# The second cross-attention of a four-layer block, rebuilt: transposed scores, two heads on the upper and lower rows of the array

## The reference, cut to the part that changes

x is 4 x 512 tokens of 128, the context 4 x 77 rows of 128; 16 heads of 64, handled as 8 pairs.

## Time and profile before

| what | value |
|---|---|
| time, median of 3 runs | 2264.32 us (2255.6 to 2265.94) |
| span of the profiled execution | 2258.9 us |
| PE busy | 2010.4 us (89%) |
| PEld (weight loads) busy | 1675.8 us (74%) |
| DVE busy | 1351.4 us (60%) |
| ACT busy | 1041.2 us (46%) |
| POOL busy | 736.8 us (33%) |

### The profile page before, as it was taken

One profiled execution on the slowest core, in us unless ns is written; L12 is line 12 of the kernel. 1 busy time (PEld: TensorE's weight loads), 2 busy tenths in 40 slices (PEclk: granted clock), 3 DMA queues, 4 the chain that ended last, 5 costly groups with the idle time before them and its releaser, 6 DMA issues. The chain is left out here.

```text
span 2258.9 us, 42627 instructions
## 1 busy us (share of the span) xinstructions
PE 2010.4 (89%) x14661; PEld 1675.8 (74%) x14661; DVE 1351.4 (60%) x3497; ACT 1041.2 (46%) x1949; POOL 736.8 (33%) x721
## 2 busy tenths in 40 slices
PE   4969999599999999999997899968869999969798
PEld 2548999488888888888886688844546889947697
DVE  5764111676767667676767544449869974547533
ACT  3544434376767667676775322224520030035443
POOL 4330110465556556565655011122321222012110
PEclk9988999699999999999998899979979999979799
DMA  1000000100000000000000000000000000000000
GB/s 34 1 20 10 19 19 10 46 1 2 1 2 1 2 2 1 2 1 2 1 1 20 1 19 18 19 17 1 0 25 21 24 30 15 0 20 1 10 23 29
DMA packets 15773, 26.65 MB, mean 12 GB/s; under 512 B 2725, under 2 KB 9410, under 8 KB 15375
## 3 DMA queue, kind: packets, MB, share of 16 engines
q1 hardware_dynamic: 15630, 24.63, 3.5%
HBM read 23.57 MB, written 1.05 MB: 11 GB/s over the span
## 5 line engine op out<-in xcount | busy, mean ns | idle before, releaser
L1251 POOL TENSOR_TENSOR sb_L_prob<-sb_L_prob,sb_L_rsums 128x589 f32<-128x589 f32 x258 | 301.2, 1167 | 309.2 <-DVE sb_L_rsums L1523 308.3
L1461 ACT ACTIVATE sb_L_probT<-banks 118x640 f32<-118x640 f32 x256 | 180.7, 706 | 192.8 <-PE banks L1338 191.5
L1433 ACT ACTIVATE sb_L_prob<-banks,sb_L_low,sb_L_qinv 128x592 f32<-128x592 f32 x258 | 217.2, 842 | 23.2 <-DVE sb_L_low L1518 22.3
L1517 DVE TENSOR_REDUCE sb_L_top<-banks 128x1 f32<-128x592 f32 x259 | 200.6, 774 | 8.9
L1338 PE MATMUL banks<-sb_ident,sb_L_prob 128*118 128x128 f32 x1280 | 184.9, 276 | 18.3 <-issue 18.3
L1338 PEld LDWEIGHTS banks<-sb_ident,sb_L_prob 128*118 128x118 f32 x1280 | 151.5, 141 | 46.2 <-issue 36.9
L86 PE MATMUL banks<-sb_L_kT_high,sb_L_q_low 128*128 128x296 f32 x518 | 179.1, 346 | 0.9 <-ACT sb_L_prob L1433 0.9
L1346 PE MATMUL banks<-sb_L_probT,sb_L_v 118*64 118x128 f32 x2580 | 174.1, 283 | 0.0
L350 POOL TENSOR_TENSOR sb_L_prob<-sb_L_prob,sb_L_rsum 128x616 f32<-128x616 f32 (+1 forms) x96 | 98.2, 1045 | 225.8 <-DVE sb_L_rsum L566 225.8
L1523 DVE RECIPROCAL sb_L_rsums<-sb_L_sums 128x1 f32<-128x1 f32 x258 | 41.9, 163 | 201.7 <-ACT sb_L_prob L1433 201.7
L1346 PEld LDWEIGHTS banks<-sb_L_probT,sb_L_v 118*64 118x64 f32 x2580 | 142.4, 140 | 23.1 <-ACT sb_L_probT L1461 15.8
(11 more groups left out here) (436 smaller groups left out, 4967.2 us busy)
## 6 DMA issues: line engine op xcount, KB each, us to landing
sb_L2f_w<-L2f_w SPq DMA_DIRECT2D x12, 256.0 KB, 2.6
sb_L2f_w<-L2f_w SPq DMA_DIRECT2D x4, 768.0 KB, 4.4
sb_L1f_w<-L1f_gu SPq DMA_DIRECT2D x8, 336.0 KB, 3.0
sb_L0f_w<-L0f_w SPq DMA_DIRECT2D x8, 259.0 KB, 2.7
sb_L0f_w<-L0f_w SPq DMA_DIRECT2D x8, 256.0 KB, 2.9
sb_L_w_all<-L_w SPq DMA_DIRECT2D x1, 1536.0 KB, 7.2
sb_L1f_w<-L1f_dn SPq DMA_DIRECT2D x8, 168.0 KB, 3.0
sb_L3f_w<-L3f_w SPq DMA_DIRECT2D x9, 129.0 KB, 2.1
```

The costliest lines, as they stand in the source:

```text
L1251: pool.tensor_tensor(x, x, rsums[:, s % RING:s % RING + 1].broadcast_to([P, NK]), ALU.mult).then_inc(normed, 1)
L1433: act.activation(prob[:, i].rearrange("p (a k) -> p a k", a=2), S[s % 2], ACT.Exp, bias=low[:, i:i + 1], scale=qinv[:, w, s:s + 1], accum_ ...
L1461: act.activation(probT[:, s % RING].rearrange("k b t -> k (b t)"), PT[:, 0:KB * P], ACT.Copy).then_inc(turn_read, 1)
L1517: step(dve.tensor_reduce(top[:, i:i + 1], S[s % 2], AX.XY, ALU.max), base)
```

```diff
+    KL, Q, NKL, NQL, V4, SUM, Y, MT, KC, NKC, VC = range(11)
+    BY_DVE = (KL, Q, Y, MT, KC)
+    PROLOGUE = [(KC, 0), (VC, 2), (NKC, 1), (KL, 7), (Q, 6), (NKL, 3), (NQL, 0), (V4, 1), (KL, 2), (Q, 7), (NKL, 6), (NQL, 3), (MT, 7)]
+    EXTRA = (KC, NKC, VC, None)
+    LOOPED = [kind for j in range(LOOP) for kind in (KL, NKL, Q, SUM, NQL, V4, EXTRA[j % BATCH], Y, MT) if kind is not None]
+    STARTS = [sum(9 - (i % BATCH == BATCH - 1) for i in range(j)) for j in range(LOOP + 1)]
+    AHEAD_EXPS, AHEAD_ADDS, AHEAD_PV = 6, 4, 5
...
+                def part_keys(turn, b, w, base=0):
+                    pool.wait_ge(k_scaled, turn + 1)
+                    step(pool.tensor_tensor(k_high[:, b, :], k_raw[:, w, :], c.one[:].broadcast_to([P, SEQ]), ALU.mult), base)
+                    pool.tensor_tensor(k_low[:, b, :], k_raw[:, w, :], k_high[:, b, :], ALU.subtract).then_inc(k_ready, 1)
...
+                def add(turn, w, k):
+                    pool.wait_ge(exped, turn * CHUNKS + k + 1 + AHEAD_EXPS)
+                    sums = total[:, w]
+                    if k == 1:
+                        pool.tensor_tensor(sums, probT[:, 0], probT[:, 1], ALU.add).then_inc(added, 1)
                     else:
+                        rows = slice(0, KEYS if k == TPB else P)
+                        pool.wait_ge(added, turn * TPB + k - 1 + AHEAD_ADDS)
+                        pool.tensor_tensor(sums[rows], sums[rows], probT[rows, k], ALU.add).then_inc(added, 1)
...
+                        add(turn, w, 1)
+                        add(turn, w, 2)
+                        part_keys(turn + 2, (b + 2) % BATCH, w, g * LINKS)
+                        add(turn, w, 3)
+                        if b == 2:
+                            part_context(g * 2 + j // BATCH + 1, (j // BATCH + 1) % 2, g * LINKS)
+                        add(turn, w, 4)
...
+                def halves(out, ones_of, moving):
+                    for h in range(2):
+                        last = pe.matmul(out[HEAD[h]], ones_of(h), moving(h), start=True, stop=True)
+                    return last
...
+                def bound(turn, b, u, k, first=False):
+                    if k == 0:
+                        pe.wait_ge(k_ready, turn + 1)
+                        pe.wait_ge(q_ready, turn + 1)
+                    if not (first and k == 0):
+                        pe.wait_ge(bound_read, turn * CHUNKS + k)
+                    if k < TPB:
+                        for h in range(2):
+                            last = pe.matmul(ps[:, 4 + h, :], q_high[HEAD[h], b, k * P:(k + 1) * P], k_high[HEAD[h], b, :], start=True, stop=True)
+                    else:
+                        for h in range(2):
+                            pe.matmul(ps[:, 4 + h, 0:TPB * CTX].rearrange("p (t k) -> p t k", t=TPB), ones[HEAD[h], :],
+                                      bcast(barred[HEAD[h], b, :], [TPB, None]), start=True, stop=False)
+                        for t in range(TPB):
+                            for h in range(2):
+                                last = pe.matmul(ps[:, 4 + h, t * CTX:(t + 1) * CTX], q_high[HEAD[h], b, t * P:(t + 1) * P], kc_high[HEAD[h], u, b, :],
+                                                 start=False, stop=t == TPB - 1)
...
+                def scores(turn, j, b, u, w, k, lead_read=None):
+                    n = turn * CHUNKS + k
+                    pe.wait_ge(exped, n - 1 + AHEAD_EXPS)
+                    slot = (j * CHUNKS + k) % 2 * 2
+                    if k < TPB:
+                        rows = P
+                        high, low = (x[:, b, k * P:(k + 1) * P] for x in (k_high, k_low))
+                    else:
+                        rows = KEYS
+                        high, low = (x[:, u, b, 0:KEYS] for x in (kc_high, kc_low))
+                    at = [ps[0:rows, slot + h, :] for h in range(2)]
+                    for h in range(2):
+                        pe.matmul(at[h], low[HEAD[h]], q_high[HEAD[h], b, :], start=True, stop=False)
+                    for h in range(2):
+                        pe.matmul(at[h], high[HEAD[h]], q_low[HEAD[h], b, :], start=False, stop=False)
+                    for h in range(2):
+                        pe.matmul(at[h], high[HEAD[h]], q_high[HEAD[h], b, :], start=False, stop=False)
+                    if k == 0:
+                        pe.wait_ge(dve_read, lead_read)
+                    for h in range(2):
+                        last = pe.matmul(at[h], ones[HEAD[h], 0:rows], lead[HEAD[h], w, :], start=False, stop=True)
...
+                def product(turn, b, u, w, k):
+                    n = turn * CHUNKS + k
+                    pe.wait_ge(exped, n + 1 + AHEAD_EXPS)
+                    if k == 0:
+                        pe.wait_ge(mixed_ready, turn + 1)
+                    for h in range(2):
+                        if k < TPB:
+                            last = pe.matmul(O[HEAD[h]], v[:, w, k, HEAD[h]], probT[:, k, h, :], start=(k == 0), stop=False)
+                        else:
+                            last = pe.matmul(O[HEAD[h]], vc[:, u, b, HEAD[h]], probT[0:KEYS, k, h, :], start=False, stop=True)
+                    last.then_inc(pv_done, 1)
...
+                        scores(turn, j, b, u, w, 0, reads_before(g, j, KL, True))
+                        bound_next(0)
+                        product_last(2)
+                        beside(KL, 2)
+                        scores(turn, j, b, u, w, 1)
+                        bound_next(1)
+                        beside(NKL, 2)
+                        product_last(3)
+                        beside(Q, 2)
+                        scores(turn, j, b, u, w, 2)
+                        bound_next(2)
+                        beside(SUM, -1)
+                        product_last(4)
+                        beside(NQL, 2)
+                        scores(turn, j, b, u, w, 3)
+                        bound_next(3)
+                        if b == BATCH - 1:
+                            pe.wait_ge(kc_ready, pair + 2)
+                        bound_next(4)
+                        beside(V4, 1)
+                        product(turn, b, u, w, 0)
+                        if b == 0:
+                            pe.wait_ge(w_moved, (pair + 1) * 32)
+                            beside_pair(KC)
+                        elif b == 1:
+                            beside_pair(NKC)
+                        elif b == 2:
+                            beside_pair(VC)
+                        scores(turn, j, b, u, w, 4)
+                        beside(Y, -1)
+                        product(turn, b, u, w, 1)
+                        beside(MT, 1)
...
+                def invert(at, inv, ready, reads):
+                    act.wait_ge(side_done, at + 1)
+                    act.activation(inv, side(at)[:, 0:inv.shape[1]], ACT.Ln, scale=1.0 / D, bias=tiny[:]).then_inc(act_read, 1)
+                    act.wait_ge(act_read, reads)
+                    act.activation(inv, inv, ACT.Exp, scale=-0.5).then_inc(ready, 1)
...
+                def exps(turn, j, b, k):
+                    n = turn * CHUNKS + k
+                    slot = (j * CHUNKS + k) % 2 * 2
+                    rows = slice(0, P if k < TPB else KEYS)
+                    act.wait_ge(scored, n + 1)
+                    act.wait_ge(pv_done, n - CHUNKS + 1 + AHEAD_PV)
+                    act.wait_ge(added, (turn - 1) * TPB + max(k, 1) + AHEAD_ADDS)
+                    if k < TPB:
+                        act.activation(probT[:, k], ps[:, slot:slot + 2, :], ACT.Exp).then_inc(exped, 1)
...
+                        exps(turn, j, b, 0)
+                        act.wait_ge(dve_read, reads_before(g, j, KL, True) + 1)
+                        act.activation(k_sq[:], k_raw[:, w, :], ACT.Square).then_inc(k_squared, 1)
+                        exps(turn, j, b, 1)
+                        act.wait_ge(k_scaled, turn + 2)
+                        invert(at(NKL), k_inv[:], k_inv_ready, reads(NKL))
+                        square_queries(at(Q))
+                        exps(turn, j, b, 2)
+                        invert_sum(at(SUM), reads(SUM))
+                        act.wait_ge(q_ready, turn + 2)
+                        invert(at(NQL), q_inv[:], q_inv_ready, reads(NQL))
+                        exps(turn, j, b, 3)
+                        take_v(at(V4), 1 - w)
+                        if b == 1:
+                            invert(at(NKC), kc_inv[:], kc_inv_ready, reads(NKC))
+                        if b == 2:
+                            take_vc(at(VC), 1 - u)
+                        exps(turn, j, b, 4)
+                        if b == 0:
+                            square_context(reads_before(g, j, KC, True) + 1)
...
+                def read_bound(turn, k, base):
+                    dve.wait_ge(bound_done, turn * CHUNKS + k + 1)
+                    if k < TPB:
+                        ins = dve.tensor_reduce(top_tok[:, :, k:k + 1].rearrange("p h k -> p (h k)"), ps[:, 4:6, :], AX.X, ALU.max)
```

(85 more changed lines are left out.)

597 lines of the change are left out of this document (259 added, 338 removed).

## The result

The changed kernel takes 2208.1 us (median of 4 runs, 2206.2 to 2210.5), the kernel before 2260.3 in the runs beside it: ratio 0.9774, 95% interval 0.9750 to 0.9798, 52 us less. The forecast was 274 less.

What follows compares the result with a forecast made beforehand. TensorE was taken to bound the stage before; after, all four engines lie within 2.1 us, GpSimd ahead. 2264 - 780 (old loop) + 496 (32 turns of 15.5 us) + 10 (setup) = 1990 us, range 1925 to 2090.

Steps and rivals of the forecast that it cites:

- Step 1: TensorE's work in a loop turn: 12.9 us, with an f32 pair over 512 columns at 0.51 and a split-type pass at 0.23.
- Step 2: Loop turn: fixed orders, one side bank, one pair of bound banks make engines miss each other by some 2 us: 15.5 us.
- Step 3: Setup of the stage, ahead of the loop: it gets longer and costs some 10 us.
- the row halves run together: TensorE in the loop: the two heads' products on upper and lower rows run together, giving 12.9 us a turn.
- The forecast's rival: TensorE in the loop: row halves run singly, 18.6 us a turn, alone about 2100 us; no chance of its own given.
- The other engines: Loop turn: VectorE 11.9 us, ScalarE 11.4, GpSimd 13.5; all four engines lie within 2.1 us, GpSimd ahead.

## Why the direction was right and the size wrong

**The main cause.** The kernel became 52 us faster (ratio 0.977) instead of 274, because a turn of the loop fell only from 24.4 to 21.95 us and not to 15.5. TensorE is still at work for nearly all of it. In a turn its products follow each other without a gap for 19.8 us (270.27 us busy of 300), where 12.9 were forecast; the gaps are 2.15 us, about what the forecast allowed. Of the 19.8, 17.0 are the prices of the products (from the smallest distances between their starts), which the forecast had too low, and some 2 us more, an estimate, come from changes of shape on the array, for which it had nothing.

Making TensorE's products cheaper would still not have given the forecast. Beside this work runs a chain of hand-overs of the same length: keys, copy, square, norm product, logarithm, queries, square, scaling, sum, its logarithm and the queries' norm product, all through one bank (7.6 us, from 900.00 to 907.57 in one turn of the trace), then the fourth reduction, the last bound, its reduction, the maximum over 8 columns, splitting the queries, adding a result, transpose and lead (7.9 us, from 910.05). Between these two parts TensorE's own order closes the ring. So what was taken off TensorE came back in large part as gaps, and links taken off the chain alone gave little; only the maximum, which lies in both, gave its time back:

| what was changed in the changed kernel | TensorE by prices | without gaps | gaps | turn | loop in the trace | kernel |
|---|---|---|---|---|---|---|
| nothing | 17.0 us | 19.8 us | 2.15 us | 21.95 us | | |
| half of the value products left out | -2.1 us | 18.0 us | 3.35 us | 21.39 us | -20 us | -23 us |
| f32 products of values, norms and sum in one pass | -3.4 us | 17.7 us | 3.2 us | 20.89 us | -34 us | -40 us |
| two hand-overs of the side bank cut | 0 | 19.75 us | 1.9 us | 21.67 us | -10 us | -19 us |
| last bound one step later | 0 | 20.0 us | 1.6 us | 21.66 us | -10 us | -19 us |
| one pass and two hand-overs cut | -3.4 us | 17.6 us | 3.5 us | 21.06 us | -30 us | -41 us |
| one pass, cut, bound later | -3.4 us | 18.1 us | 5.25 us | 23.36 us | +45 us | +37 us |
| whole maximum left out | -2.8 us | 16.6 us | 2.1 us | 18.66 us | -101 us | -107 us |

The last column compares ratios to the kernel before, whose runs beside the experiments were 2 to 10 us slower than those beside the changed kernel; so gains of 10 to 20 us are better read from the loop. "Without gaps" is by modelled ends of products, and can hide waits of 0.1 to 0.3 us.

**Step 1, TensorE's work of 12.9 us a turn: wrong, 17.0 by prices and 19.8 without gaps. This is the larger miss.** The forecast took a pair of f32 products over 512 columns at 0.51 us; it takes 0.87 to 0.96. That came from a misread row: ten records in 0.64 us were taken for ten products of 128 columns, but the trace makes two records of an f32 product, so they were five. The products counted at the wrong price are five for the values, two for norms, one for the sum, and V and Y. Split-type products were priced rightly where shapes do not change (0.23 us a pass), but a term was put at nothing without a reason: next to a change of shape (128 rows of the array to two times 64, or 128 output rows to 64) the distance is 0.32 to 0.34, and a turn has 15 or 16 changes. An estimate of what they cost: the plainest turn takes 20.7 us, of which 16.7 are prices and 1.5 waits, and 2.5 are left, in which short waits are counted too. No run took the changes alone out. What the f32 price was worth is measured: with all f32 products of values, norms and sum in one pass the sum of prices is 13.6 us, close to the forecast, and the turn is 20.89. So of the 6.45 us a turn by which the forecast missed, 1.1 is this price.

**Step 2, some 2 us for engines that miss each other (2.6 with the distance from TensorE's work to the turn): right in size by chance, wrong in its nature.** The gaps of TensorE are 2.15 us a turn in the changed kernel. Three causes are visible. The wait of TensorE for the bound banks is 1.3 us in a turn (29.1 us in 22 waits). Once in the loop body of eight turns, TensorE's instructions come late (13.1 us in three gaps of the 500 us, none of which ends a wait for another engine), with a stretch at half clock after it (0.50 granted from 830 to 834 us, after a gap of 4.8 us); such a turn took 27.3 to 28.0 us, about 0.65 us in the mean turn (the kernel before had gaps of this kind too, 13.0 us in the same 500 us). The third lies on the chain: the maximum over 8 columns takes 0.17 us where GpSimd is idle and 1.40 in that turn, from 913.01 to 914.41, when an addition of 2.35 us that had started at 912.03 ends at 914.38. By the Trainium skill, "SBUF — State Buffer", section "Who interferes with whom", a VectorE instruction with two SBUF inputs contends with a GpSimd instruction that reads SBUF, and the port pair that they share is an exclusive lock; the maximum reads two operands from SBUF, and the trace agrees. But an allowance added to the sum of work is not how these act: with 3.4 us less work by prices the gaps grew by 1.1 us. The forecast would have had to follow the hand-overs around a turn once: that chain was in the diff.

**Step 3, longer setup of 10 us: wrong, 27.5.** The time from the stage's start to its first scores went from 38.9 to 66.4 us. Part of it is again VectorE beside GpSimd:

```profile
418.63 3.60 POOL L1229 TENSOR_TENSOR sb_L_w_high<-sb_L_w_all,sb_one 128x2048 fp32r<-128x2048 f32 x1
419.17 8.22 DVE L1597 TENSOR_SCALAR sb_L_cstage<-sb_L_cx,sb_L_cwork 77x128 f32<-77x128 f32 x4
```

Four small instructions that took 1.11 us in the kernel before take 8.22 while GpSimd splits the weights; the first scores also stand behind the keys, queries, norms and bounds of the first turns, one after another.

**Right: the row halves run together.** The forecast's rival said that products on upper and lower rows might run one after the other. Two of them take 0.23 us, as one alone does. By the Trainium skill, "TensorEngine Tiling (Array Packing)", section "Key Properties", different tiles of the array can load and multiply in parallel; the traces here agree. For column halves only this is shown, that they cost nothing extra: two f32 halves take 0.91 us where the whole takes 1.05, and with norms, V and Y issued as whole products the kernel was 19 us slower.

**The other engines: prices right, order wrong.** The large instructions were at most 10% off (reduction 1.23 us, exponential 1.01, addition 2.37). But the engines did not end up within 2.1 us of each other with GpSimd ahead. In the mean turn VectorE is busy for 13.2 us (forecast 11.9), GpSimd for 12.0 (13.5) and ScalarE for 10.9 (11.4), against 17.0 by prices and 19.8 without gaps of TensorE.

**The sum.** Loop -77 us, setup +27.5, together -50; the two spans differ by 50.3. (The stages ahead took 6.5 us longer and those behind 7.3 us less in the profiled executions, which nearly cancel.)

**Where the gain could still be had.** Taking the maximum off the scores costs 107 us (4.9% of the changed kernel), the most of any single part: its own products, 2.8 us a turn, and the chain from the last bound over the transpose to the lead. An order with fewer changes of shape was not tried, nor was letting two engines read the side bank at the same time. What stays open is how the remaining waits divide between the side bank, the bound banks and VectorE beside GpSimd. They don't add up: the later bound gained 19 us alone (10 in the loop) and lost 79 where TensorE's work and the side bank's links had been cut, as a cast of 0.43 us on the chain then fell into GpSimd's addition and took 2.45, and TensorE waited up to 3.9 us for what follows it. A cast has one input only; the same section of the Trainium skill says that casts can enter a mode that uses the shared port pair too, and the cast here ends 0.3 us after the addition.

## What to carry to other kernels

Follow the hand-overs once around the loop and price that chain, as well as each engine's sum. Where both are near the length of a turn, work saved on one engine alone comes back only in part: here 27 to 31% of what was saved by prices. Where products of different shapes follow each other, price the changes too. Ahead of pricing a product from a count of records, find out from the program how many products the count stands for. On a chain, keep VectorE's small instructions with two SBUF inputs and its casts out of the time in which GpSimd streams a long addition.

## What the runs showed of the hardware

- An f32 product of 512 columns takes 1.05 us, two halves of 64 output rows together 0.87 to 0.96, one pass of split type 0.23 for a pair on the two row halves; the trace has two records for each f32 product.
- Before and after a change of shape (128 rows to two times 64, or the other way) the distance of two starts of split-type products is 0.32 to 0.34 us instead of 0.23.
- Products on the two row halves need not alternate in the program: issued head after head they still started in pairs, except in the chunk in which a wait for a semaphore stood between them (+0.5 us a turn).
- An instruction of VectorE over 8 columns can take 1.4 to 1.9 us, and a cast 2.45 instead of 0.43, when GpSimd adds 1024 columns at that time; both end with the addition.
- Stretches of TensorE at half clock follow gaps of only 3.5 to 4.8 us within an otherwise busy loop (0.50 granted from 830 to 834 us in the changed kernel, behind a gap of 4.8 us).
